# Attention scores in one product over 128 columns instead of four over 32

## The chip, the core and the metric

The kernel runs on one core of one Trainium2 chip. The time is the device time of one execution in microseconds. The core has TensorE (matrix products, with a queue of weight loads of its own beside the products), VectorE, ScalarE, GpSimd and the DMA queues. They run side by side and are ordered only by semaphores.

## What is computed

The input x is 16 images of 56 x 56 positions with 32 channels. Three layers follow one another: a windowed attention with an MLP on 7 x 7 windows, a full attention within each image, and a mixture of experts. The change lies in the second:

```
x = x + _L0_conv_ref(_gn(x), ...)
t = _to_tokens(x)                          # 16 x 3136 x 32
t = t + _L1_attn_ref(_ln_t(t), Wq, bq, Wk, bk, Wv, bv)
t = t + _L1_ffn_ref(_ln_t(t), gate_w, gate_b, weight1, weight2)

# _L1_attn_ref:
q = x @ Wq + bq;  k = x @ Wk + bk;  v = x @ Wv + bv
scores = jnp.einsum('bqd,bkd->bqk', q, k) / jnp.sqrt(d)
attn = jax.nn.softmax(scores, axis=-1)
out = jnp.einsum('bqk,bkd->bqd', attn, v)
return out + x
```

The score matrix of an image is 3136 x 3136.

## The kernel before

For each image the scores are computed twice. The *first scores* (`produce`, line 1697) give, for a tile of 128 queries and a block of 448 keys, the products from which VectorE takes the largest of each row (L1301). Twenty-five query tiles by 7 key blocks make 175 units an image. The largest values become a row that `max_row` (L1709) puts beside the queries. The *second scores* (`second_scores`, L1725) are laid out the other way: a tile of 128 keys by a chunk of 512 queries (six chunks of 512, one of 64), in fp16, with that row as the 97th row of the contraction. ScalarE takes their exponential (L943). The *values product* (`key_sums`, L1749) multiplies the exponentials, in fp32, with the values: 32 columns of the array for each key tile, so that up to four lie beside one another in the four column groups of the array, each adding into its own 32 partitions of one PSUM bank. The *output product* (`out_values`, L1760) turns the sums of a chunk into tokens, with whole 128 x 128 weights, twelve products for a chunk of 512.

A matrix product on TensorE is a weight load (PEld) of one operand and a stream of the other. Whether it uses 32 columns of the array or all 128 is decided by how many columns the weights have. In the kernel before, each tile of 128 score rows is written by four products: the weights are four slices of 32 columns, the results go to partitions 0 to 31, 32 to 63, 64 to 95 and 96 to 127 of the same PSUM bank, and the streamed operand is the same for all four. Rows write the tile as `96*32` or `97*32` (rows times columns of the weights).

The order of the work is fixed in the program. An image is cut into 25 *turns* (`image_steps`, lines 1775 to 1801). In a turn TensorE issues first scores (for later query tiles, or the next image) and second scores alternately, about seven units of the one and six of the other; in 7 turns of an image one output product stands after the third of them. At the end of the turn comes the values product for the exponentials of the turn before, and within it, in 7 turns, `max_row`. The first scores use four PSUM banks in a ring (semaphore `ring`, released by VectorE), the second scores three (semaphore `exp`, released by ScalarE); a unit is released when its last product is done. The image ends with one turn in which the second scores are of the last chunk, 64 columns each, eight to a bank.

Of the kernel before, what the change touches and what calls it, by code (L numbers as in the profile page):

```python
# [14 lines left out]
B, H, W, C = 16, 56, 56, 32  # L15
# [17 lines left out]
T = 128  # L33
NT = -(-S // T)
TL = S - (NT - 1) * T
KN = 448
NK = S // KN
QC = 4 * T
# [62 lines left out]
def conv_attention_moe(nc, a, cst_d, out):  # L101

    ctx = ExitStack()
    with ctx:
# [5 lines left out]
        def sem(name):  # L110
            return ctx.enter_context(nc.semaphore(name))
# [83 lines left out]
        q2 = [xpad[i][:, 0:(S + PAD) // 2].bitcast(F16) for i in range(2)]  # L195
        k2 = [xpad[i][:, S // 2:S + PAD // 2].bitcast(F16) for i in range(2)]
# [36 lines left out]
        ps = ctx.enter_context(nc.psum_tensor("ps", [128, 8, 512], F32))  # L233

        def cv(name, parts=128, at_=0):
# [31 lines left out]
        att = {n: sem("attn_" + n) for n in (  # L267
            "load0", "load1", "score1", "ring", "maxall", "mrow", "score2", "exp",
            "av", "acopy", "ahigh", "alow", "out", "rden", "o", "tok", "sum", "mean", "diff", "square", "ss", "var", "rstd", "xf")}
# [29 lines left out]
        def chunk_cols(c):  # L299
            return min(QC, S - QC * c)  # L300
# [65 lines left out]
        MB, RB = 4, 4  # L366

        def turn(j, total, banks):

            m = j % banks  # L370
            return m, (j - banks + 1 if j >= banks else -((total - 1 - m) % banks))
# [58 lines left out]
        def place_of(w, last):  # L430

            return w - int(last and w > row_unit[NQ])
# [1036 lines left out]
        def _(pe):  # L1469
# [221 lines left out]
            def produce(b, p, u, m_):  # L1691

                if u == 0:
                    pe.wait_ge(att[f"load{p}"], b * 56 + 112 - 56 * p)
                t, m = u // NK, u % NK
                for g in range(4):
                    last = pe.matmul(ps[C * g:C * (g + 1), MB + m_, 0:KN], q2[p][0:96, T * t + C * g:T * t + C * (g + 1)],  # L1697
                                     k2[p][0:96, KN * m:KN * m + KN], start=True, stop=True)
                last.then_inc(att["score1"], 1)

            def max_row(b, p, c, w, done=0):

# [10 lines left out]
            def second_scores(b, p, x, i, last_image):  # L1713

                c = steps2[x][0]
                if x == first_of[c] and i == 0:
                    pe.wait_ge(att["exp"], b * NUNIT + 2 + row_unit[c] if c else
                               1 if isinstance(b, int) and b == 0 else b * NUNIT + 2 + row_unit[NQ] - NUNIT)
                w, m, _, _, mine = units[x][i]
                bank, done = turn(place_of(w, last_image), 1 if isinstance(b, int) and b == 0 else NUNIT, SB)  # L1720
                if not (isinstance(b, int) and 1 + b * NUNIT + done <= 0):
                    pe.wait_ge(att["exp"], 1 + b * NUNIT + done)
                for t, at_ in mine:
                    for g in range(4):
                        last = pe.matmul(ps[C * g:C * (g + 1), bank, at_ % QC:at_ % QC + chunk_cols(c)],  # L1725
                                         k2[p][0:97, T * t + C * g:T * t + C * (g + 1)],
                                         q2[p][0:97, QC * c:QC * c + chunk_cols(c)], start=True, stop=True)
                last.then_inc(att["score2"], 1)

            def key_sums(b, p, x, last_image=False):  # L1730
# [44 lines left out]
            def image_steps(b, p, first=False, last=False):  # L1775
                for k in range(NTURN):
                    mine = [(x, i) for x in turns[k] for i in range(len(units[x]))]
                    for what, j in turn_steps(k, last):
                        if what == "out":
                            c, late = j  # L1780
                            if not (late and first):
                                wait_for_bank(b, (what, j), first, last)
                                out_values(b - late, c, bank_of[what, j])
                        if what == "first":
                            ahead, u = jobs[j]
                            wait_for_bank(b, (what, j), first, last)
                            produce(b + ahead, (p + ahead) % 2, u, bank_of[what, j])
                        if what == "second":
                            second_scores(b, p, *mine[j], last)
                    for i, x in enumerate(turns[k - 1]):  # L1790
                        if k:
                            key_sums(b, p, x, last)
                        elif not first:
                            key_sums(b - 1, 1 - p, x)
                        if i == 0 and k in row_turn and not (last and row_turn[k] == NQ):
                            c = row_turn[k]
                            bank, done = turn(row_unit[c], 1 if isinstance(b, int) and b == 0 else NUNIT, SB)
                            if c == NQ:
                                max_row(b + 1, 1 - p, 0, bank, 1 + b * NUNIT + done)
                            else:  # L1800
                                max_row(b, p, c, bank, 1 + b * NUNIT + done)
# [43 lines left out]
            for u in range(AHEAD):  # L1845
                if u >= RB:
                    pe.wait_ge(att["ring"], u - RB + 1)
                produce(0, 0, u, u % RB)
# [144 lines left out]
```

## Time and profile before

| | |
|---|---|
| median of 3 runs | 2720.07 us (2718.46 to 2720.92) |
| the profiled execution | 2720.07 us, its span 2718.3 us |
| mean granted TensorE clock | 0.969 |
| busy: TensorE, weight loads, VectorE, ScalarE, GpSimd | 2570.2, 1335.7, 2359.1, 2052.3, 800.9 us |
| attention part | from about 838 us (first L1697) to about 2607 us (last L1760) |

Busy time is the time in which at least one instruction of the engine is under way. The ends of products are modelled and overlap the next product, so a group's mean duration is longer than the time by which it moves its engine on; the distance from one start to the next is what counts. The granted clock is given as a share of 2.4 GHz. In rows that merge several instructions, x is their number and the start is that of the first. The chain of waits is followed back from the last instruction, and its pieces lie by the ends of the instructions, so its times stand some 0.17 us behind the starts of the timeline.

### The profile page before, as it was taken

The page shows a single profiled execution, that of the slowest core. Times are in us where ns is not written, and L with a number is a line of the kernel's source. Part 1 is how long each engine was busy: PE and PEld are TensorE (multiplying, and loading weights), DVE is VectorE, ACT ScalarE, POOL GpSimd, SP SyncE. Part 2 cuts the span into 40 slices and gives each one's busy share as a digit, 9 for nine tenths or more (in the row PEclk, how much of TensorE's full clock was granted, in tenths as well). Part 3 has the DMA queues.
Part 4 walks back from the last instruction along what each step waited for, and adds up shares of the span by engine and source line. Part 5 has one row for each costly group of instructions (what it writes and reads, how often), then busy time and mean ns, then how long its engine had stood idle before and what let it go on. Part 6 is the DMA issues. An engine that isn't in the chain of part 4 may idle for free.

```text
span 2718.3 us, 97786 instructions
## 1 busy us (share of the span) xinstructions
PE 2570.2 (95%) x42881; PEld 1335.7 (49%) x42881; DVE 2359.1 (87%) x4336; ACT 2052.3 (75%) x3927; POOL 800.9 (29%) x730
## 2 busy tenths in 40 slices
PE   4899999999778999999999999999999999999977
PEld 3455555555353444454444444444444544444447
DVE  5799999999658999999999999999999999999933
ACT  4688888888754777777777777777777777777762
POOL 0566666666400221212212212122121221221210
PEclk6899999999987999999999999999999999999987
DMA  3000000000075010010110100101101011010003
GB/s 104 8 20 20 26 20 26 20 20 26 25 311 124 2 26 22 7 26 3 27 26 2 26 17 13 26 2 27 27 3 27 10 19 26 2 26 3 2 1 96
DMA packets 92733, 84.60 MB, mean 31 GB/s; under 512 B 61108, under 2 KB 82197, under 8 KB 91285
## 3 DMA queue, kind: packets, MB, share of 16 engines
q1 hardware_dynamic: 92085, 78.29, 10.9%
q8 instruction: 337, 5.52, 0.9%
q14 instruction: 87, 0.71, 0.1%
q10 hardware_dynamic: 224, 0.07, 0.0%
HBM read 39.60 MB, written 32.11 MB: 26 GB/s over the span
## 4 chain that ended last, share of the span: by engine, by line
PE 83%; DVE 7%; ACT 6%; issue 2%; DMA 1%; SPq 1%; POOL 0%; POOLq 0%; DVEq 0%; ACTq 0%
PE ps L1725 21%; PE ps L1749 20%; PE ps L1697 20%; PE ps L1528 3%; DVE arena L1192 3%; PE ps L1547 2%; PE ps L1520 2%; PE ps L1538 2%; PE ps L1559 2%; PE ps L1819 1%; ACT arena L773 1%; PE ps L1760 1%; DVE arena L1301 1%; PE ps L1575 1%; PE ps L1598 1%
## 5 line engine op out<-in xcount | busy, mean ns | idle before, releaser
L1301 DVE TENSOR_REDUCE arena<-ps 128x1 f32<-128x448 f32 x2800 | 1540.1, 615 | 126.7 <-PE ps L1697 123.9
L943 ACT ACTIVATE arena<-ps 128x512 f32<-128x512 f32 (+1 forms) x2464 | 1252.2, 610 | 292.9 <-PE ps L1725 292.0
L1697 PE MATMUL ps<-arena 96*32 96x448 f16 x11200 | 1089.9, 357 | 12.0 <-DVE arena L1293 8.6
L1725 PE MATMUL ps<-arena 97*32 97x512 f16 x11200 | 995.0, 356 | 3.6 <-ACT arena L943 1.7
L1749 PE MATMUL ps<-arena 128*32 128x512 f32 (+2 forms) x7712 | 642.5, 437 | 1.4 <-ACT arena L930 0.8
L1725 PEld LDWEIGHTS ps<-arena 97*32 97x32 f16 x11200 | 293.2, 95 | 439.1 <-ACT arena L943 315.8
L1697 PEld LDWEIGHTS ps<-arena 96*32 96x32 f16 x11200 | 350.9, 97 | 156.4 <-DVE arena L1301 22.1
L1749 PEld LDWEIGHTS ps<-arena 128*32 128x32 f32 x7712 | 285.0, 109 | 279.2 <-issue 164.3
L664 POOL CAST wsmall<-arena 128x512 f16<-128x512 f32 (+1 forms) x112 | 62.5, 558 | 1001.8 <-ACT arena L930 970.1
L601 POOL TENSOR_TENSOR arena<-arena 113x784 f32<-113x784 f32 x128 | 192.7, 1505 | 156.5 <-DVE arena L1168 156.5
L596 POOL TENSOR_TENSOR arena<-arena 113x784 f32<-113x784 f32 x128 | 192.7, 1505 | 86.8 <-DVE arena L1157 86.8
L656 POOL TENSOR_TENSOR tok<-arena,tok 128x128 f32<-128x128 f32 (+1 forms) x112 | 47.8, 427 | 343.3 <-DVE arena L1323 343.3
L1547 PE MATMUL ps<-cst,arena 113*128 113x113 f32 x1024 | 127.0, 267 | 5.0 <-POOL arena L601 2.9
L1528 PE MATMUL ps<-arena 64*49 64x196 f32 x2048 | 117.4, 338 | 12.2 <-DVE arena L1192 9.4
L1150 DVE TENSOR_TENSOR arena<-ps,relb 113x784 f32<-113x784 f32 x128 | 118.8, 928 | 10.8 <-PE ps L1528 10.8
L1547 PEld LDWEIGHTS ps<-cst,arena 113*128 113x128 f32 x1024 | 100.6, 142 | 55.9 <-issue 36.9
L1157 DVE TENSOR_REDUCE arena<-arena 113x16 f32<-113x784 f32 x128 | 123.8, 967 | 3.4
L1165 DVE TENSOR_REDUCE arena<-arena 113x16 f32<-113x784 f32 x128 | 123.1, 961 | 1.9
L785 ACT ACTIVATE arena<-arena 113x784 f32<-113x784 f32 x128 | 109.7, 857 | 16.8 <-POOL arena L596 16.8
L666 POOL TENSOR_TENSOR wsmall<-arena,wsmall 128x512 f16<-128x512 f32 (+1 forms) x112 | 116.5, 1040 | 9.0
L930 ACT ACTIVATE arena<-ps 128x512 f32<-128x512 f32 x96 | 57.3, 597 | 68.9 <-PE ps L1749 68.9
L1520 PE MATMUL ps<-arena,cst 64*64 64x392 f32 x384 | 85.5, 522 | 16.1 <-ACT arena L764 14.2
(189 smaller groups left out, 2650.3 us busy)
## 6 DMA issues: line engine op xcount, KB each, us to landing
arena<-qk_scratch SPq DMA_DIRECT2D x96, 196.0 KB, 4.0
qk_scratch<-arena SPq DMA_DIRECT2D x16, 448.0 KB, 5.2
arena<-ximg SPq DMA_DIRECT2D x16, 400.0 KB, 7.0
arena<-in_x SPq DMA_DIRECT2D x4, 1568.0 KB, 10.8
xa_scratch<-arena SPq DMA_DIRECT2D x32, 196.0 KB, 1.9
res_scratch<-arena SPq DMA_DIRECT2D x32, 196.0 KB, 2.0
arena<-xa_scratch SPq DMA_DIRECT2D x4, 1568.0 KB, 9.3
arena<-res_scratch SPq DMA_DIRECT2D x4, 1568.0 KB, 13.1
```

The lines of the kernel that those rows point to most:

```text
L596: pool.tensor_tensor(s3, s3, mx[0:113, u % 2, :].rearrange("p (m o) -> p m o", o=1) .broadcast_to([113, GB * NH, L]), ALU.subtract).then_i ...
L601: pool.tensor_tensor(pr[0:113, i, :].rearrange("p (m k) -> p m k", k=64)[:, :, 0:L], ex[0:113, i, :].rearrange("p (m k) -> p m k", k=L), m ...
L943: act.activation(pk[0:rows, x % DEPTH, QC * m:QC * m + n], ps[0:rows, w % SB, 0:n], ACT.Exp, scale=float(C) ** -0.5).then_inc(att["exp"], 1)
L1157: dve.tensor_reduce(mx[0:113, u % 2, :], sc[0:113, u % 2, :].rearrange("p (m k) -> p m k", k=L), AX_X, ALU.max)\
L1165: dve.tensor_reduce(mx[0:113, 2 + i, :], ex[0:113, i, :].rearrange("p (m k) -> p m k", k=L), AX_X, ALU.add)\
L1301: dve.tensor_reduce(mxp[0:rows, p, u:u + 1], ps[0:rows, MB + m, 0:KN], AX_X, ALU.max)\
L1520: last = pe.matmul(ps[r, ZB, 0:CT], cv("mean")[r, r], sq[r, :], start=True, stop=True)
L1528: last = pe.matmul(ps[64 * hf:64 * hf + L, k, NH * L * i:NH * L * (i + 1)], qz[64 * k:64 * k + 64, i, w], kz[64 * k:64 * k + 64, :, w], st ...
L1547: last = pe.transpose(ps[:, PT_ + k, 128 * n:128 * n + 113], pr[0:113, i, 128 * m:128 * m + 128], ident(113))
L1697: last = pe.matmul(ps[C * g:C * (g + 1), MB + m_, 0:KN], q2[p][0:96, T * t + C * g:T * t + C * (g + 1)], k2[p][0:96, KN * m:KN * m + KN], ...
L1725: last = pe.matmul(ps[C * g:C * (g + 1), bank, at_ % QC:at_ % QC + chunk_cols(c)], k2[p][0:97, T * t + C * g:T * t + C * (g + 1)], q2[p][0 ...
L1749: last = pe.matmul(ps[C * g:C * (g + 1), AVB, w * h:w * h + w], vf[p][:, t, :], pk[:, x % DEPTH, at_ + w * h:at_ + w * h + w], start=(t < ...
```

## The change

Both kinds of scores are now written by one product over all 128 columns. The operands, the PSUM banks, the waits and the semaphore increments are the same; the increment that sat on the last of four products sits on the only one. The lines after the first edit move up by 1, 3, then 4: L1697 becomes L1696, L1725 becomes L1722, L1749 L1745 and L1760 L1756.

```diff
--- before.py
+++ after.py
@@ -1693,10 +1693,8 @@
                 if u == 0:
                     pe.wait_ge(att[f"load{p}"], b * 56 + 112 - 56 * p)
                 t, m = u // NK, u % NK
-                for g in range(4):
-                    last = pe.matmul(ps[C * g:C * (g + 1), MB + m_, 0:KN], q2[p][0:96, T * t + C * g:T * t + C * (g + 1)],
-                                     k2[p][0:96, KN * m:KN * m + KN], start=True, stop=True)
-                last.then_inc(att["score1"], 1)
+                pe.matmul(ps[:, MB + m_, 0:KN], q2[p][0:96, T * t:T * t + T], k2[p][0:96, KN * m:KN * m + KN],
+                          start=True, stop=True).then_inc(att["score1"], 1)
 
             def max_row(b, p, c, w, done=0):
 
@@ -1721,10 +1719,8 @@
                 if not (isinstance(b, int) and 1 + b * NUNIT + done <= 0):
                     pe.wait_ge(att["exp"], 1 + b * NUNIT + done)
                 for t, at_ in mine:
-                    for g in range(4):
-                        last = pe.matmul(ps[C * g:C * (g + 1), bank, at_ % QC:at_ % QC + chunk_cols(c)],
-                                         k2[p][0:97, T * t + C * g:T * t + C * (g + 1)],
-                                         q2[p][0:97, QC * c:QC * c + chunk_cols(c)], start=True, stop=True)
+                    last = pe.matmul(ps[:, bank, at_ % QC:at_ % QC + chunk_cols(c)], k2[p][0:97, T * t:T * t + T], q2[p][0:97, QC * c:QC * c + chunk_cols(c)],
+                                     start=True, stop=True)
                 last.then_inc(att["score2"], 1)
 
             def key_sums(b, p, x, last_image=False):
```

TensorE's queue at the end of a turn and the beginning of the next, before (L1697 first scores, L1725 second scores, L1749 values product, L1760 output product; the shape is that of the result, partitions by columns):

```order
L1725 MATMUL ps<-arena 32x512 x4
L1697 MATMUL ps<-arena 32x448 x4
L1749 MATMUL ps<-arena 32x512 x4
L1749 MATMUL ps<-arena 32x256 x4
L1697 MATMUL ps<-arena 32x448 x4
L1725 MATMUL ps<-arena 32x512 x4
L1697 MATMUL ps<-arena 32x448 x4
L1760 MATMUL ps<-wvh,wsmall 128x33
L1760 MATMUL ps<-wvl,wsmall 128x33
```

And the same place after the change:

```order
L1722 MATMUL ps<-arena 128x512
L1696 MATMUL ps<-arena 128x448
L1745 MATMUL ps<-arena 32x512 x4
L1745 MATMUL ps<-arena 32x256 x4
L1696 MATMUL ps<-arena 128x448
L1722 MATMUL ps<-arena 128x512
L1696 MATMUL ps<-arena 128x448
L1756 MATMUL ps<-wvh,wsmall 128x33
L1756 MATMUL ps<-wvl,wsmall 128x33
```

Where four products with 32 partitions each stood, one with 128 stands. The values product keeps its 32 partitions, and the output product its 128. The order of the units hasn't moved, and the queues of the other engines are as they were.

## Rows read from the trace of the kernel before

**Rows 1.** The page: busy time (1), chain (4), costliest groups (5).

```profile
PE 2570.2 (95%) x42881; PEld 1335.7 (49%) x42881; DVE 2359.1 (87%) x4336; ACT 2052.3 (75%) x3927; POOL 800.9 (29%) x730
...
PE ps L1725 21%; PE ps L1749 20%; PE ps L1697 20%; PE ps L1528 3%; DVE arena L1192 3%; PE ps L1547 2%; PE ps L1520 2%; PE ps L1538 2%; PE ps L1559 2%; PE ps L1819 1%; ACT arena L773 1%; PE ps L1760 1%; DVE arena L1301 1%; PE ps L1575 1%; PE ps L1598 1%
...
L1697 PE MATMUL ps<-arena 96*32 96x448 f16 x11200 | 1089.9, 357 | 12.0 <-DVE arena L1293 8.6
L1725 PE MATMUL ps<-arena 97*32 97x512 f16 x11200 | 995.0, 356 | 3.6 <-ACT arena L943 1.7
```

**Rows 2.** Engine time in one image: us, busy, count, granted clock, DMA share, GB/s.

```profile
1085.66:1194.80 109.14, 108.92 (x1985) 52.88 (x1985) 100.60 (x201) 85.25 (x169) 23.24 (x26) 1.00 0.10 17
```

**Rows 3.** Chain of waits, two stretches: start us, length us, what it runs through.

```profile
1501.02 0.19 PE ps L1697 x4
1501.21 0.40 PE ps L1760 x12
1501.61 0.33 PE ps L1725 x4
...
1503.77 1.29 PE ps L1749 x16
1505.06 0.19 PE ps L1697 x4
1505.25 0.22 PE ps L1725 x4
...
1103.08 0.40 PE ps L1760 x12
1103.48 0.33 PE ps L1725 x4
```

**Rows 4.** Timeline: start us, us, engine, line, tile, count, idle before and releaser.

```profile
1505.58 3.49 ACT L943 ACTIVATE arena<-ps 128x512 f32<-128x512 f32 x7 [1.04 <-PE ps L1725]
```

**Rows 5.** Timeline of the weight loads (PEld), late in a turn.

```profile
1100.11 0.10 PEld L1725 LDWEIGHTS ps<-arena 97*32 97x32 f16 x4 [0.34 <-ACT arena L943]
...
1100.60 0.10 PEld L1725 LDWEIGHTS ps<-arena 97*32 97x32 f16 x4 [0.37 <-ACT arena L943]
```

**Rows 6.** Timeline of TensorE in the preparation, whole tiles of 128 columns.

```profile
783.25 0.92 PE L1819 MATMUL ps<-arena,wqk 128*128 128x448 f32 x2
784.00 0.63 PE L1828 MATMUL ps<-cst,arena 128*128 128x128 f32 x4
```

**Rows 7.** Timeline of TensorE around one output product (L1760).

```profile
1500.84 0.36 PE L1697 MATMUL ps<-arena 96*32 96x448 f16 x4
1501.14 0.19 PE L1760 MATMUL ps<-wvh,wsmall 128*128 128x33 f16 x1
1501.18 0.18 PE L1760 MATMUL ps<-wvl,wsmall 128*128 128x33 f16 x1
...
1501.43 0.18 PE L1760 MATMUL ps<-wvh,wsmall 128*128 128x33 f16 x1
1501.54 0.40 PE L1725 MATMUL ps<-arena 97*32 97x512 f16 x4
```

**Rows 8.** Timeline of TensorE in the first part, windows cut at three places.

```profile
505.01 0.65 PE L1547 MATMUL ps<-cst,arena 113*128 113x113 f32 x5
505.58 0.54 PE L1538 MATMUL ps<-wp,arena 128*49 128x128 f32 x6
...
505.20 0.45 PE L1547 MATMUL ps<-cst,arena 113*128 113x113 f32 x3
...
506.16 0.93 PE L1594 MATMUL ps<-arena,cst 128*128 128x392 f32 x2
507.02 0.55 PE L1528 MATMUL ps<-arena 64*49 64x196 f32 x8
```

**Rows 9.** Timeline of the weight loads (PEld) at both kinds of place.

```profile
1501.13 0.10 PEld L1760 LDWEIGHTS ps<-wvh,wsmall 128*128 128x128 f16 x1 [0.40 <-issue]
...
1503.40 0.31 PEld L1749 LDWEIGHTS ps<-arena 128*32 128x32 f32 x8
```

**Rows 10.** Groups of instructions by form: the row product.

```profile
L1709 PE MATMUL ps<-negid,mq 128*1 128x128 f16 x384 | 37.0, 218 | 0.0
```

## The prediction

> **What bounds the kernel now.** I read the page first [rows 1]: TensorE is busy for 95% of the span, and the two lines that the change touches, with the values product L1749, are 61% of the chain that ended last. Then one image of the attention part, 1085.66 to 1194.80 us [rows 2]: in 109.14 us TensorE is busy 108.92, VectorE 100.60, ScalarE 85.25, at a granted clock of 1.00, which is the upper of its two levels (2.4 GHz). A busy TensorE is not yet a streaming one, so the steps themselves come from the chain of waits [rows 3]: a group of four 448-column products moves the chain on by 0.19 us, a group of four 512-column ones by 0.22 (0.41 the pair), and the values product of a turn by 1.29. The four products of a group therefore run beside one another, in four groups of 32 columns of the array: 448 columns in 0.19 us is one column per tick for all four together. The reader should see that nothing is waiting for issue here, and that the step from L1697 into L1749 and the one from L1749 into L1697 are as short as any other (0.19 and 1.29, no gap).
>
> Who waits for TensorE: ScalarE is starved 1.04 us at the start of a turn, from the end of its stock of three banks until the first L1725 after the values product [rows 4]. Later in a turn TensorE waits for ScalarE: in the PEld rows a pair takes 0.49 us instead of 0.41 (1100.11 to 1100.60) [rows 5]. So a turn is a loop: values product, first scores, ScalarE restarted, its exponentials, and the last L1725 of the turn released by them. Both the TensorE path and the ScalarE path contain the values product and its two ends; time put there is paid in full.
>
> **What the change takes away.** 11200 + 11200 products [rows 1] become 2800 + 2800. Not one column is saved: one product over 128 columns of the array streams the same 448 or 512 columns as the four did together. What a whole product costs stands at L1819, whose two records of 448 fp32 columns (two passes each) take 784.00 − 783.25 = 0.75 us, 0.377 each, so 0.188 for 448 fp16 columns and 0.215 for 512 [rows 6]: a pair 0.403 to 0.405 against 0.41. That is 6 ns by 2400 pairs (16 images, six full chunks, 25 key tiles), 14 us at most. Where ScalarE gates the turn it gains nothing; of some 13 groups in a turn about 3 lie outside that stretch, plus a part of the turns with an output product, which are not gated. I take 5 us. The instructions that go were issued beside the stream: zero. The weight load of a whole tile is short too: twelve L1760 products, each with its own 128x128 fp16 load, follow one another at 0.025 us (1501.18 to 1501.43, ten steps) [rows 7].
>
> **What the change adds: the shape of the tile alternates.** Now scores and values all use 32-column tiles; only the output product L1760 is a whole one (128*128). What such an alternation costs is visible there [rows 7]: from the L1697 group at 1500.84 to L1760 at 1501.14 is 0.30 us instead of 0.19; the first two L1760 are 0.04 apart instead of 0.025; from the last one, at 1501.43, to L1725 is 0.11 instead of 0.025. By the chain: 0.40 + 0.33, where 12 × 0.025 + 0.22 = 0.52 would do: 0.21 us for two changes of shape [rows 3]. It is no wait for the operands of L1760: another output product, 398 us earlier, has the same 0.40 + 0.33 to the digit [rows 3]. And it is seen elsewhere. In the first part of the kernel eight L1547 (113*128) follow at 0.095 (505.01 to 505.20, two steps), the last ahead of L1538 (128*49) needs 505.58 − 505.20 − 0.19 = 0.19: 0.095 for the change. Two L1594 of 392 columns should take 2 × 0.377 × 392/448 = 0.66 and take 507.02 − 506.16 = 0.86: 0.20, the change and, beside it, a second weight load of 128 fp32 columns that isn't hidden [rows 8]. At L1749 the loads of two groups (x8) are now issued under the L1697 stream before it; the load of L1760 is issued only at 1501.13, with its product [rows 9]. So a change costs the emptying of the array, near 0.10, and then one exposed load.
>
> Afterwards every turn has two changes. There are 25 turns in an image (24 for six query chunks, one for the last) and 16 images: 400. Into the values product: L1697 to L1749 becomes 0.188 + 0.095 instead of 0.19, so 0.09, and one exposed fp32 load of 32 columns, a quarter of the 0.10 just seen, 0.025: 0.115. Out of it: 0.105 more, and the 0.013 of the second whole load: 0.12. Together 0.235 by 400 = 94 us. The row product L1709 lies inside the values product and stays between 32-column tiles: zero.
>
> The change also removes changes: the output product now stands among whole products. 16 × 7 = 112 of them at 0.21 = 23.5 us back.
>
> After each wait for ScalarE (some 26 in an image, by the pitch in the timeline) the first load is exposed; 5 ns more than now, 2 us.
>
> Sum: 94 − 23.5 − 5 + 2 = 67 us. The profiled execution took 2720.07 us, its span 2718.3 and 1.8 around it; it is also the median of the three runs (2718.46 to 2720.92). Forecast 2787 us, +2.5%.
>
> **Bounds.** Per turn at least 0.19 (twice 0.095, both loads hidden under the long streams), the excursions as above, and the whole 14 us gained: 76 − 23.5 − 14 = 38, 2758. At most 0.10 twice and a full 0.10 for the fp32 loads: 0.30 by 400 = 120, less 23.5, nothing gained: 96, 2817. In the upper half lies also that four column groups need no longer be in step now, and L1709 (37.0 us in all [rows 10]) uses one of them beside L1749; the next whole product must wait for all four. I count it as zero, since L1697 already waits for the last group, and leave it in the range.
>
> The Trainium skill, "TensorEngine Tiling (Array Packing)", Key Properties, says that changing the tiling mode, not merely the tile, drains the engine. The trace agrees, with the 0.10 us worked out above; without such a drain the sum would be that of rival 2.
>
> **Rivals.**
> 1. Slower, but less: the added pauses take the place of TensorE's waits for ScalarE. Those are 26 × 0.07 = 1.9 us an image, 30 us in all; 2757. For it: the waits are there [rows 5]. Against: ScalarE begins its exponentials only after the second pause, so its later release moves along. 7%.
> 2. Faster: the pauses at L1760, L1538 and L1594 belong to those instructions (operands, fp32 loads), and L1749 has none since its loads are ready. Then the 5 to 14 us of the pairs remain: 2706 to 2715. It decides as soon as a turn's two pauses together are under (23.5 + 5)/400 = 0.07 us, if the output product gives its own back. For it: L1749 has never been seen next to a whole tile. Against: three kinds of neighbour, fp16 and fp32, in both directions, show 0.095 to 0.11. 4%.
> 3. A whole load that is slow and exposed. If a 128-column fp16 load took as long as the exposed fp32 one (0.10), each exit would cost 0.09 more, 36 us, and each of the 25 × 16 last-chunk products of 64 columns, now 0.03 per group, 0.07 more, 28 us: 2851. Against: the 0.025 steps of L1760. 3%.
>
> The Trainium skill, "TensorE: Matmul & The Clock Gate", LDWEIGHTS, gives a load as its columns divided by 1.2 GHz, 107 ns for 128; an estimate by it is rival 3, while its section on fast weight load has 128 columns of fp16 read in four parts at once, at a multiple of that rate. This trace, with a load and a product every 25 ns, bears out the second.
>
> **Chances.** The forecast's own mechanism 84%, rivals 7, 4 and 3, the remaining 2% that it comes out as no change (pauses and returns cancel near 0.07 us a turn). What the measurement can tell from no change is about 0.2%, 5.4 us. Slower 0.94 (84 + 7 + 3), same 0.02, faster 0.04. Range 2756 to 2812: it takes in rival 1 and most of the bounds.
>
> **What would show it.** In the changed trace: whole L1696 to L1722 steps of 0.19 and 0.215; 0.28 from the last L1696 into the values product instead of 0.19; its last step, 0.21 before, 0.31 to 0.32; L1756 entered 0.19 after L1696 and left within 0.03; ScalarE's wait at the start of a turn 1.04 grown to about 1.2; an image of 109.1 us grown to 113.3; VectorE's busy share lower, its busy time the same; the clock 1.00. It would be wrong if the step into L1745 stays at 0.19, if the image grows by less than 2 us, or if the granted clock leaves 1.00 within the attention part.

## The result, and the profile after

The changed kernel takes 2769.26 us (median of 4 runs, 2768.53 to 2772.22) against 2719.27 (4 runs, 2716.42 to 2720.92): 1.019 times as long, 95% interval 1.0177 to 1.0203. The forecast was 2787 in a range of 2756 to 2812. The direction came out, and so did what a change of shape costs; the size was 67 us and is 50, because one step of the prediction, on where a pause can hide, does not hold for a good part of the turns.

The page of the changed kernel, busy times, the groups of scores and the waits of VectorE and ScalarE (columns as in [rows 1]; the row product, L1709 before, is L1707 here):

```profile
span 2768.7 us, 64186 instructions
...
PE 2618.6 (95%) x26081; PEld 1229.8 (44%) x26081; DVE 2358.9 (85%) x4336; ACT 2056.0 (74%) x3927; POOL 798.9 (29%) x730
...
PE ps L1745 22%; PE ps L1696 20%; PE ps L1722 20%; PE ps L1528 3%; DVE arena L1192 3%; PE ps L1547 2%; PE ps L1520 2%; PE ps L1538 2%; PE ps L1559 2%; PE ps L1815 1%; ACT arena L773 1%; DVE arena L1301 1%; PE ps L1575 1%; PE ps L1598 1%; PE ps L1602 1%
...
L1301 DVE TENSOR_REDUCE arena<-ps 128x1 f32<-128x448 f32 x2800 | 1540.0, 613 | 177.0 <-PE ps L1696 175.3
L943 ACT ACTIVATE arena<-ps 128x512 f32<-128x512 f32 (+1 forms) x2464 | 1251.0, 610 | 321.8 <-PE ps L1722 314.0
L1696 PE MATMUL ps<-arena 96*128 96x448 f16 x2800 | 998.9, 357 | 15.2 <-DVE arena L1293 8.6
L1722 PE MATMUL ps<-arena 97*128 97x512 f16 x2800 | 936.5, 355 | 2.9 <-ACT arena L943 1.4
```

The same two groups of VectorE and ScalarE on the page of before:

```profile
L1301 DVE TENSOR_REDUCE arena<-ps 128x1 f32<-128x448 f32 x2800 | 1540.1, 615 | 126.7 <-PE ps L1697 123.9
L943 ACT ACTIVATE arena<-ps 128x512 f32<-128x512 f32 (+1 forms) x2464 | 1252.2, 610 | 292.9 <-PE ps L1725 292.0
```

33600 instructions of TensorE and its weight loads are gone, and the busy time of VectorE and ScalarE is almost the same. Both now wait longer for TensorE: VectorE 175.3 us instead of 123.9, ScalarE 314.0 instead of 292.0. A busy time of 95% both before and after would tell nobody that the kernel has become slower.

One image, by the stretches of each engine, is 112.35 us long where [rows 2] has 109.14; the clock is 1.00 in both:

```profile
1091.62:1203.97 112.35, 111.92 (x935) 46.38 (x934) 100.67 (x201) 85.55 (x168) 23.15 (x26) 1.00 0.09 17
```

One turn and its output product in the chain of waits (start, length, what), to be laid beside [rows 3]:

```profile
1107.36 0.19 PE ps L1696
1107.55 1.43 PE ps L1745 x16
1108.98 0.30 PE ps L1696
1109.27 0.22 PE ps L1722
1109.49 0.19 PE ps L1696
1109.68 0.30 PE ps L1756 x12
1109.98 0.22 PE ps L1722
```

The values product moves the chain on by 1.43 instead of 1.29, and the first score after it by 0.30 instead of 0.19. The output product takes 0.30 and the second score behind it 0.22, where they were 0.40 and 0.33: its two changes of shape are gone, as forecast. And a pair of scores is still 0.19 + 0.22: one product over 128 columns moves the chain on as four over 32 did, to the 0.01 us that the rows show. Taken from the starts of all groups, the two steps are 0.192 and 0.219 us in both traces (medians).

The same turn in the timeline of TensorE, and its weight loads:

```profile
1107.19 0.35 PE L1696 MATMUL ps<-arena 96*128 96x448 f16 x1
1107.48 1.50 PE L1745 MATMUL ps<-arena 128*32 128x512 f32 x16
1108.91 0.36 PE L1696 MATMUL ps<-arena 96*128 96x448 f16 x1
...
1107.48 0.16 PEld L1745 LDWEIGHTS ps<-arena 128*32 128x32 f32 x8 [0.40 <-ACT arena L943]
```

From L1696 to the values product it is 0.29 (0.19 before): the forecast said 0.28. From the L1696 ahead of the values product to the one behind it, 1107.19 to 1108.91, it is 1.72 where the chain of before has 0.19 + 1.29 = 1.48: 0.24 for the two changes, where the forecast said 0.235. The loads of the values product are issued at 1107.48, with their product, and no longer under the stream before it [rows 9]. The releaser named there (ScalarE) is not the cause: the exponentials that L1745 needs are those of the turn before.

### The profile page after: what moved, and what is told of

Read it like the earlier page. It is cut to its first block, busy times and chain, and to the rows that moved or that the text cites. A ratio compares the mean times of both kernels' runs of the same rounds, so it can differ in the third digit from the quotient of the medians.

```text
span 2768.7 us, 64186 instructions
## 1 busy us (share of the span) xinstructions
PE 2618.6 (95%) x26081; PEld 1229.8 (44%) x26081; DVE 2358.9 (85%) x4336; ACT 2056.0 (74%) x3927; POOL 798.9 (29%) x730
## 4 chain that ended last, share of the span: by engine, by line
PE 83%; DVE 7%; ACT 5%; issue 2%; DMA 1%; SPq 1%; POOL 0%; POOLq 0%; DVEq 0%; ACTq 0%
PE ps L1745 22%; PE ps L1696 20%; PE ps L1722 20%; PE ps L1528 3%; DVE arena L1192 3%; PE ps L1547 2%; PE ps L1520 2%; PE ps L1538 2%; PE ps L1559 2%; PE ps L1815 1%; ACT arena L773 1%; DVE arena L1301 1%; PE ps L1575 1%; PE ps L1598 1%; PE ps L1602 1%
## 5 line engine op out<-in xcount | busy, mean ns | idle before, releaser
L1301 DVE TENSOR_REDUCE arena<-ps 128x1 f32<-128x448 f32 x2800 | 1540.0, 613 | 177.0 <-PE ps L1696 175.3
L943 ACT ACTIVATE arena<-ps 128x512 f32<-128x512 f32 (+1 forms) x2464 | 1251.0, 610 | 321.8 <-PE ps L1722 314.0
L1696 PE MATMUL ps<-arena 96*128 96x448 f16 x2800 | 998.9, 357 | 15.2 <-DVE arena L1293 8.6
L1722 PE MATMUL ps<-arena 97*128 97x512 f16 x2800 | 936.5, 355 | 2.9 <-ACT arena L943 1.4
L1745 PE MATMUL ps<-arena 128*32 128x512 f32 (+2 forms) x7712 | 642.7, 441 | 0.8 <-ACT arena L930 0.8
L1722 PEld LDWEIGHTS ps<-arena 97*128 97x128 f16 x2800 | 249.7, 97 | 412.6 <-ACT arena L943 296.2
L1745 PEld LDWEIGHTS ps<-arena 128*32 128x32 f32 x7712 | 262.0, 109 | 350.7 <-ACT arena L943 200.5
L1696 PEld LDWEIGHTS ps<-arena 96*128 96x128 f16 x2800 | 273.8, 98 | 292.6 <-DVE arena L1301 134.1
L930 ACT ACTIVATE arena<-ps 128x512 f32<-128x512 f32 x96 | 57.3, 597 | 75.3 <-PE ps L1745 75.3
L921 ACT ACTIVATE arena<-ps 1x512 f16<-1x512 f32 (+1 forms) x112 | 60.0, 536 | 57.7 <-PE ps L1707 57.0
```

Of the source, the lines that this page charges most:

```text
L943: act.activation(pk[0:rows, x % DEPTH, QC * m:QC * m + n], ps[0:rows, w % SB, 0:n], ACT.Exp, scale=float(C) ** -0.5).then_inc(att["exp"], 1)
L1301: dve.tensor_reduce(mxp[0:rows, p, u:u + 1], ps[0:rows, MB + m, 0:KN], AX_X, ALU.max)\
L1696: pe.matmul(ps[:, MB + m_, 0:KN], q2[p][0:96, T * t:T * t + T], k2[p][0:96, KN * m:KN * m + KN], start=True, stop=True).then_inc(att["scor ...
L1722: last = pe.matmul(ps[:, bank, at_ % QC:at_ % QC + chunk_cols(c)], k2[p][0:97, T * t:T * t + T], q2[p][0:97, QC * c:QC * c + chunk_cols(c) ...
L1745: last = pe.matmul(ps[C * g:C * (g + 1), AVB, w * h:w * h + w], vf[p][:, t, :], pk[:, x % DEPTH, at_ + w * h:at_ + w * h + w], start=(t < ...
```

## Where the 50 us lie

I measured each turn in both traces, from the first record of its values product to the first of the next, and sorted the 399 of them by what stands in them. The sums add up to 50.9 us; the two spans differ by 50.4 (2768.7 − 2718.3), as the stretches ahead of the first of these turns and behind the last are together 0.5 shorter.

| the turn holds | turns | before, us | after, us | difference | sum, us |
|---|---|---|---|---|---|
| scores and values product only | 114 | 4.276 | 4.467 | +0.191 | +21.8 |
| also the last key tile; ScalarE copies the sums | 64 | 4.253 | 4.426 | +0.173 | +11.1 |
| also the row product L1709 | 111 | 4.456 | 4.561 | +0.106 | +11.8 |
| also an output product | 110 | 4.395 | 4.451 | +0.057 | +6.2 |

Within the first kind, the 94 turns with eight first and seven second scores are 0.212 longer (the 15 turns of the last chunk are less regular). My 0.235 for a bare turn was nearly right. The row-product turns are where the forecast went wrong: they pay half. Beside 0.235 a turn, and 0.025 for a turn with an output product, they fall short by 14.3 us, the bare turns by 5.0 and those with the last key tile by 3.9; the output-product turns exceed it by 3.4.

What happens there can be read in the traces. Before the change, TensorE and its loads around one row product, and ScalarE:

```profile
1092.34 0.59 PE L1749 MATMUL ps<-arena 128*32 128x512 f32 x2
1092.50 0.22 PE L1709 MATMUL ps<-negid,mq 128*1 128x128 f16 x1
...
1094.01 0.35 PE L1697 MATMUL ps<-arena 96*32 96x448 f16 x1
1094.11 0.40 PE L1725 MATMUL ps<-arena 97*32 97x512 f16 x3
...
1094.20 0.38 PE L1725 MATMUL ps<-arena 97*32 97x512 f16 x1
...
1094.11 0.10 PEld L1725 LDWEIGHTS ps<-arena 97*32 97x32 f16 x4 [0.22 <-ACT arena L921]
...
1091.72 1.56 ACT L943 ACTIVATE arena<-ps 128x512 f32<-128x512 f32 x3
1093.47 0.59 ACT L921 ACTIVATE arena<-ps 1x512 f16<-1x512 f32 x1 [0.18 <-PE ps L1709]
```

After it:

```profile
1116.51 0.62 PE L1745 MATMUL ps<-arena 128*32 128x512 f32 x2
1116.58 0.22 PE L1707 MATMUL ps<-negid,mq 128*1 128x128 f16 x1
...
1118.39 0.38 PE L1722 MATMUL ps<-arena 97*128 97x512 f16 x1
...
1115.80 1.56 ACT L943 ACTIVATE arena<-ps 128x512 f32<-128x512 f32 x3
1117.67 0.59 ACT L921 ACTIVATE arena<-ps 1x512 f16<-1x512 f32 x1 [0.30 <-PE ps L1707]
```

Before, the row product starts 0.16 us after the values product; it waits for a PSUM bank that an exponential of ScalarE sets free. After, it is 0.07. In both traces it begins 0.14 to 0.15 us (medians) after the end of the exponential before it, in the 80 turns like this one as in the other 31, so it is held up by that exponential in both kernels. The pause of 0.09 on entering the values product lies over this wait and costs nothing.

The pause on leaving is paid. The row product writes partition 96 and so uses the fourth column group alone. In that group the values product, the first scores and the second scores follow one another without a gap before the change: the fourth product of L1697 starts at 1094.01, that of L1725 at 1094.20. A unit of scores is released when its last product is done, so this group sets the pace. From the row product to that fourth L1725 it is 1.70 us (1092.50 to 1094.20), and to L1722 in the changed kernel 1.81 (1116.58 to 1118.39): 0.10 more, one change of shape. There is a second wait in these rows which looks as if it mattered: ScalarE copies the row (L921) until 1093.47 + 0.59 = 1094.06, and the other three products of L1725 start only behind it, at 1094.11. They are ready earlier than the fourth even so, and after the change L1722 comes 0.13 behind the end of the copy; in these turns the copy holds nothing up.

So the loop of these turns did not begin at the values product, but ran through exponential, row product and the fourth column group; my step "time put there is paid in full" holds there for the pause on leaving and not for the one on entering. Over the 80 turns the three parts of the turn say the same: 0.09 less from the values product to the row product, 0.10 more from there to the last product of the first second scores, 0.10 more from there to the next values product.

The turns with the last key tile show a smaller case of the same: the first exponential of the turn waits behind ScalarE's copy of the sums (L930). Before, ScalarE:

```profile
1098.48 0.60 ACT L930 ACTIVATE arena<-ps 128x512 f32<-128x512 f32 x1 [0.76 <-PE ps L1749]
1098.97 1.57 ACT L943 ACTIVATE arena<-ps 128x512 f32<-128x512 f32 x3
```

The L1725 it needs began at 1098.42, 0.55 before the exponential; after the change the distance is 0.48 (1104.86 to 1105.34). In the 94 bare turns, where no copy stands before it, it is 0.50 and 0.48. So some 0.05 were slack before, and 0.212 − 0.173 = 0.04 of the pauses went into it. This is read from the traces; no run tests it.

## The experiments

Seven kernels, each timed against the kernel before on the same chip. Its median was 2721.86 us beside "only the first scores", "the changed kernel with the row product later" and "both edits", and 2720.71 beside the other four.

**Two products over 64 columns.** Both scores in the kernel before:

```diff
-for g in range(4):
-    last = pe.matmul(ps[C * g:C * (g + 1), ...], q2[p][0:96, T * t + C * g:T * t + C * (g + 1)], ...
+for g in range(2):
+    last = pe.matmul(ps[64 * g:64 * (g + 1), ...], q2[p][0:96, T * t + 64 * g:T * t + 64 * (g + 1)], ...
```

> Both kinds of scores as two products over 64 columns each instead of four over 32 (or one over 128). Everything else as before. Theory A (any change of the tile's shape empties the array, whatever the two shapes are): the values product (32 columns) is entered and left with a change in all 400 turns, as in the changed kernel, and the output product (128) keeps its own two changes; the 50 us measured for the change come back, plus the 23 us that the output product had given back: about 2792 us, 2780 to 2800. Theory B (only a whole tile costs something, since its weights or its result need all four column groups): 64 columns are not a whole tile, so 2719 us, within 5.

Measured: 2798.91 us, ratio 1.029 (1.0274 to 1.0306). The timeline of TensorE:

```profile
1504.58 0.36 PE L1697 MATMUL ps<-arena 96*64 96x448 f16 x2
1504.87 1.50 PE L1749 MATMUL ps<-arena 128*32 128x512 f32 x16
```

From 64-column scores into the 32-column values product it is 0.29 again. Theory A holds and B falls: what costs is that the shape changes, not that a tile is whole. It came out 7 us above the middle of what was expected.

**The output product over 32 columns**, in the kernel before:

```diff
 for part, w in ((uh, wvh), (uh, wvl), (ul, wvh)):
-    last = pe.matmul(ps[:, MB + m, ...], part[:, T * i:T * i + T], w[:, :], ...
+    for g in range(4):
+        last = pe.matmul(ps[C * g:C * (g + 1), MB + m, ...], part[:, T * i + C * g:T * i + C * (g + 1)], w[:, :], ...
```

> The kernel before, with the output product L1760 written by four products over 32 columns too (48 small ones instead of 12), so that the attention part holds a single shape. Theory A: the 0.21 us of two changes go at 112 places, and a group of four costs about 0.028 us where one product cost 0.025, 0.036 us more for twelve: 0.17 x 112 = 19 us less, 2700 us. Rival (the pause at L1760 is its own wait for operands and loads): 2719 to 2724 us.

Measured: 2711.46 us, ratio 0.9965 (0.9952 to 0.9978); 9 us less, half of what was expected. The timeline:

```profile
1100.25 0.36 PE L1697 MATMUL ps<-arena 96*32 96x448 f16 x4
1100.44 0.19 PE L1761 MATMUL ps<-wvh,wsmall 128*32 128x33 f16 x4
...
1100.63 0.23 PE L1761 MATMUL ps<-wvl,wsmall 128*32 128x33 f16 x4
1100.69 0.25 PE L1761 MATMUL ps<-wvh,wsmall 128*32 128x33 f16 x8
...
1100.79 0.21 PE L1761 MATMUL ps<-wvh,wsmall 128*32 128x33 f16 x4
1100.82 0.41 PE L1725 MATMUL ps<-arena 97*32 97x512 f16 x4
```

The pauses are gone on both sides: 0.19 from L1697 to L1761 (0.30 in [rows 7]) and 0.03 from the last group of four to L1725 (0.11). So the pause was no wait of the output product's own, and the rival falls. But the twelve groups take 0.38 us from 1100.44 to 1100.82, and not 12 × 0.028 = 0.34: the first seven follow at 0.025 and one in the middle at 0.06; behind it each single product starts some 0.008 after the one before, 0.034 for a group, and the four column groups stay out of step. From L1697 to L1725 it is 0.57 instead of 0.70, but a part of that goes into the lag of the fourth group; the turns with an output product became 0.084 us shorter (measured as in the table), 9.3 us in all. What holds the groups up I did not find out. The even 0.008 would fit a limit on how fast single products are issued, which no run tests.

**The changed kernel with the output product over 32 columns.** The same edit in the changed kernel.

> The changed kernel (whole scores), with the output product over 32 columns as above: now the output product has a change on either side again. Theory A: 0.21 + 0.036 us at 112 places more than the changed kernel, 2769 + 27 = 2796 us. If the pause came with whole tiles as such, the output product would now be cheaper: 2769 or below.

Measured: 2796.71 us, ratio 1.0276 (1.026 to 1.0291). That is 27 us above the changed kernel, as expected. One and the same edit takes 9 us off one kernel and puts 27 on the other: its price depends on the shape of its neighbours. The output-product turns go from 4.451 to 4.668 us, every other kind of turn stays within 0.001.

**Only the first scores over 128 columns.** The first edit of the change alone.

> Only the first scores (L1697) over 128 columns; the second scores stay at four over 32. The two alternate in the queue, so the shape changes some 5530 times in place of 221. Theory A: 0.10 us for each, less what lies under TensorE's waits for ScalarE (30 us): 2719 + 5300 x 0.10 - 30 = 3220 us, 3180 to 3320. Theory B': a change costs only where the data type changes too (fp16 scores, fp32 values), so between fp16 scores of two shapes nothing: below 2800.

Measured: 3233.59 us, ratio 1.1885 (1.1863 to 1.1906). The chain of waits:

```profile
1500.57 0.33 PE ps L1723 x4
1500.90 0.29 PE ps L1696
1501.19 0.33 PE ps L1723 x4
```

0.33 and 0.29 where it was 0.22 and 0.19: 0.10 or 0.11 for each change, between two fp16 products that read nearly the same rows, so neither the data type nor the values product is needed for it. The total lies in the expected range, and the other theory would have stayed below 2800. By the total it is 0.096 us: 3233.6 − 2721.9, divided by 5309, which is the number of changes in the order of the program (5530) less that of the kernel before (221).

**The row product later.** In the kernel before, after the second step of the values product:

```diff
-if i == 0 and k in row_turn and not (last and row_turn[k] == NQ):
+if i == 1 and k in row_turn and not (last and row_turn[k] == NQ):
```

> The kernel before, with the row product L1709 issued after the second step of the values product instead of after the first. Why: in the turns with a row product the change cost 0.10 us instead of the 0.19 to 0.22 of the other turns. Theory C: L1709 waits for a PSUM bank that ScalarE frees 0.05 us after the values product has begun, and TensorE loses 0.10 to 0.13 us there; the pause of the changed kernel lies over that wait. Later in the queue the wait is met: 0.10 x 111 = 11 us less, 2708 us. Theory D (the turns cost less because column groups out of step are brought into step, and not because of a wait): 2719 us, within 3.

Measured: 2717.83 us, ratio 0.9989 (0.998 to 0.9998): 3 us, not 11. TensorE, its loads and ScalarE:

```profile
1094.24 1.03 PE L1749 MATMUL ps<-arena 128*32 128x512 f32 x8
1095.11 0.22 PE L1709 MATMUL ps<-negid,mq 128*1 128x128 f16 x1
...
1095.76 0.35 PE L1697 MATMUL ps<-arena 96*32 96x448 f16 x1
1096.17 0.40 PE L1725 MATMUL ps<-arena 97*32 97x512 f16 x4
...
1096.17 0.10 PEld L1725 LDWEIGHTS ps<-arena 97*32 97x32 f16 x4 [0.53 <-ACT arena L921]
...
1095.53 0.59 ACT L921 ACTIVATE arena<-ps 1x512 f16<-1x512 f32 x1 [0.34 <-PE ps L1709]
```

The wait for the bank is gone, as theory C said: the values product with its row product is 0.146 us shorter, first record to last, in the 80 turns of this kind. But ScalarE gets the row later, copies it until 1096.12, and now all four products of L1725 wait for that copy, the fourth too, which could have followed its first scores at 1095.76 + 0.19 = 1095.95: these turns are 0.11 us longer. In the other 31, in which the values product has four steps, the block shortens by 0.34 and the turn by 0.337. 80 × 0.11 − 31 × 0.337 = −1.6, the difference of the two spans (2716.7 and 2718.3). One wait took the place of another. Theory D is not borne out, since the block did shorten, and in the kernel before the lag of the fourth group brings nothing back when it goes (the path from the row product on is 0.10 longer after the change, as worked out above). But the run did not decide by its total time, as I had wanted.

**The changed kernel with the row product later.** The same edit.

> The changed kernel, with the row product moved in the same way. Theory C: ScalarE's release has come by the time the pause ends, so there is nothing left to gain: 2769 us, at most 3 below; the distance between the two kernels with the row product late is then about 60 us instead of 50. Theory D: no change either, but the distance stays at 50.

Measured: 2772.18 us, ratio 1.0187 (1.0173 to 1.0201); the runs spread from 2766.51 to 2775.79. Against the changed kernel that is no change within this spread. The distance to the kernel before with the same edit is 54 us (53 if each is taken against the kernel before on its own chip), between the 60 of theory C and the 50 of D. By turns: the row-product turns of the first kind differ by 0.108 between the two kernels with the row late, and those with four steps by 0.189 instead of 0.096. In the first kind the second scores start 0.05 us behind the end of the copy in both kernels, so with the row late it is the pause on leaving that lies over a wait, and the change costs half. In the other kind no wait for the bank is left and L1722 starts 0.27 behind the copy: the change costs 0.19. That agrees with the reading of the traces, in a part of the turns only; a run that takes away both waits at once is missing.

**Both edits in the kernel before.**

> The kernel before with both edits, the output product over 32 columns and the row product late. By theories A and C the gains add: 2719 - 19 - 11 = 2689 us. If the two gains are one (both only fill the same wait for ScalarE), about 2700.

Measured: 2706.73 us, ratio 0.9953 (0.9939 to 0.9966). The gains add, as nearly as the spread of the runs can tell (9 and 3, and 15 measured for both), but each was smaller than expected, so neither 2689 nor 2700 was met. This version beats both kernels: 0.5% under the one before.

## The prediction against the measurement, point by point

- **That a product less gains nothing, and a pair 6 ns**: wrong by the small term. The pair is 0.19 + 0.22 in both chains; 5 us were credited and none came in this way. The 0.377 of L1819 was a rate of fp32 records, and did not carry over to single fp16 products. In another place something came: a single product starts, and is finished, some 10 ns earlier than the last of four. In the 94 bare turns the exponential follows the last product of the first second scores after 0.478 us instead of 0.490, and from there to the last product of the last second scores it is 2.598 instead of 2.618. Those 0.020 are about what the bare turn (0.212) is short of 0.235; they are a reading of the traces, which no run isolates.
- **The price of a change, 0.095 to 0.105 and one exposed load**: right. Entering 0.29 instead of 0.19 (forecast 0.28), leaving 0.30 in the chain for L1696, 0.31 from the last product of the values product to the scores behind it (forecast 0.31 to 0.32), and 0.096 on average over 5309 changes.
- **400 turns at 0.235, 94 us**: the mis-sized term. It held for the bare turns (0.212), not for the 64 turns with ScalarE's copy of the sums (0.173), and in the 111 turns with the row product it was 0.106. The sentence that failed is that both the path of TensorE and that of ScalarE contain the values product and both its ends, so that nothing can lie over a wait. I had worked that out on a turn without a row product. And "the row product lies inside the values product: zero" counted only its shape, and not what it waits for: a bank that ScalarE frees. The pause on entering, 0.09, lies over that wait: 111 × (0.212 − 0.106) = 11.8 us.
- **Rival 1**, the pauses in the place of waits for ScalarE, had 7% and 30 us (26 × 0.07 is 1.8 an image and not 1.9, 29 in all). It happened in part: not at the waits that I had counted (late in a turn; these remain, the loads wait 296.2 us for L943 in the changed kernel's trace and 315.8 before), but at two I hadn't: in front of the row product, and in front of the first exponential behind ScalarE's copy of the sums.
- **112 output products at 0.21 back, 23.5 us**: right where the turn was free to shorten. The chain shows 0.52 for 0.73, and 92 of the 110 turns cost 0.04 or less, and two 0.07, instead of 0.21 to 0.24. In the other 16, one an image, they cost 0.22: the longest are 4.96 us in the kernel before, and the first scores wait there for VectorE. The waits ahead of the first scores rose from 12.0 us to 15.2 in all, and 16 × (0.22 − 0.03) = 3 us of the return went there.
- **Rival 2** (faster) and **rival 3** (a slow whole load) did not occur. The steps of L1756 stayed at 0.025 us.
- **ScalarE's wait at the start of a turn**, forecast at about 1.2: the trace has 1.20 and 1.22. **The image**, forecast at 113.3: 112.35. **The clock**: 1.00.

## What to carry to other kernels

Read the shape of the weights (rows times columns) along TensorE's queue, and count the places at which it changes: each cost about 0.10 us here, whatever the two shapes and types were. Four products over 32 columns beside one another cost no more than one over 128, where each streamed 448 or 512 columns (with 33 they cost more); if the neighbours use 32 columns, leave them so, and when you change one operation price its neighbours too. And before you call a pause paid in full, look at every kind of turn: a turn that holds an extra product with a wait of its own has its own loop. Where products lie beside one another in the column groups, follow the group that ends last: a wait of the other three is no wait of the loop.

## What the runs showed of the hardware that I had not expected

- One fp16 product over 128 columns takes the same step as four over 32 columns side by side, to the 0.01 us that the chain shows: 0.19 for 448 columns and 0.22 for 512 (0.192 and 0.219 by the starts). I had expected 3 ns less for each.
- 48 products over 32 columns of the array, each streaming 33 columns, don't keep up the pace of 12 whole ones: 0.38 us against the 0.30 that the chain shows for L1756, with a step of 0.06 us in the middle and 0.034 for each group behind it.
- Between 64 and 32 columns a change costs as much as between 128 and 32: 0.29 instead of 0.19 from the scores to the values product.
